# Rows of maxima on ScalarE's queue, the fillings and the inverse deviation moved, and four banks for the last batch's transposed scores

## The edit

ScalarE issues the transfer of the maxima right behind its copy, after a wait on that copy, instead of SyncE between two stacking transfers. The fillings are issued two batches sooner, behind batch 11 instead of batch 13; since more tokens are still to come there, they are twelve instead of eight. On GpSimd the inverse deviation of the second layer norm stands ahead of the store of the sorted rows. In the last batch, the odd chunks of the transposed scores go to `ps_s`, which is free by then, so that two chunks can be in work.

```diff
--- before.py
+++ after.py
@@ -115,7 +115,7 @@
         second_bits, second_mask = sb("second_bits", [P, 1]), sb("second_mask", [P, 1], I32)
         row_of = [sb(f"row_of{i}", [P, TJ], I32) for i in range(2)]
         n_so_far = sb("n_so_far", [P, 1])
-        FILL_BATCH = NB - 3
+        FILL_BATCH = NB - 5
         FILLS = (TS + (NB - 1 - FILL_BATCH) * S) // P
         fill_slot = sb("fill_slot", [P, FILLS], I32)
 
@@ -248,6 +248,10 @@
         CONSTS = 13
         TABLES = 7
 
+        def scores_t(b, c):
+
+            return ps_s if b.n == NB - 1 and c % 2 else ps_t
+
         def pipeline(step):
 
             for s in range(NB + LAGS):
@@ -304,13 +308,6 @@
                 for t in range(TT):
                     sp.dma_start(comb[b.pair][:, t, 2 * D:3 * D], rows_dram[b.n:b.n + 1, 3 * D:4 * D].to_broadcast([P, D])
                                  ).then_inc(last_in[b.pair], 16)
-
-            def load_maxima(b):
-
-                if b.off:
-                    return
-                sp.wait_ge(mt_ready, b.n + 1)
-                sp.dma_start(qs[b.third][R:RM, :, :], mx_rows[:]).then_inc(maxrows_in, 16)
 
             def stack(b, part, side, parts, stacked, ready, done):
 
@@ -362,7 +359,6 @@
             def step(at):
                 rest_of_weights(at(0))
                 stack_q(at(1), 0)
-                load_maxima(at(3))
                 stack_q(at(1), 1)
                 stack_k(at(1), 0)
                 stack_q(at(1), 2)
@@ -472,15 +468,21 @@
                 if c == 0:
                     pe.wait_ge(maxrows_in, 16 * (b.n + 1))
 
-                wait(pe, exp_done, CH * b.n + c)
+                dst = scores_t(b, c)
+                if b.n == NB - 1:
+                    wait(pe, exp_done, CH * b.n + max(c - 1, 0))
+                    if c == 1:
+                        pe.wait_ge(max_done, 2 * CH * NB)
+                else:
+                    wait(pe, exp_done, CH * b.n + c)
                 tile, h0, n = ST[c]
                 width = S - P * tile
                 a_bank = 512 // width
                 for h in range(n):
-                    pe.matmul(ps_t[:, h * width:(h + 1) * width], ks[b.third][0:RM, h0 + h, tile * P:(tile + 1) * P],
+                    pe.matmul(dst[:, h * width:(h + 1) * width], ks[b.third][0:RM, h0 + h, tile * P:(tile + 1) * P],
                               qs[b.third][0:RM, h0 + h, tile * P:S], start=h % a_bank == 0, stop=False)
                 for bank in range(2):
-                    mm = masked(ps_t[:, bank * 512:(bank + 1) * 512], a_bank, 0, past_b)
+                    mm = masked(dst[:, bank * 512:(bank + 1) * 512], a_bank, 0, past_b)
                 mm.then_inc(st_done, 1)
 
             def values(b, g, *users):
@@ -842,6 +844,8 @@
 
                 wait(act, maxrows_in, 16 * b.n)
                 act.activation(mx_rows[:], BANK["MT"][0:3 * NH, 0:P].bitcast(BF16), ACT.Copy).then_inc(mt_ready, 1)
+                act.wait_ge(mt_ready, b.n + 1)
+                act.dma_start(qs[b.third][R:RM, :, :], mx_rows[:]).then_inc(maxrows_in, 16)
 
             def exponentials(b, c):
                 if b.off:
@@ -853,7 +857,7 @@
 
                     act.wait_ge(w_lo, ALL_SPLITS)
                 tile, h0, n = ST[c]
-                act.activation((p0, p1)[tile][:, h0:h0 + n, :], ps_t[:].rearrange("p (h s) -> p h s", h=n), ACT.Exp, scale=SCALE).then_inc(exp_done, 1)
+                act.activation((p0, p1)[tile][:, h0:h0 + n, :], scores_t(b, c)[:].rearrange("p (h s) -> p h s", h=n), ACT.Exp, scale=SCALE).then_inc(exp_done, 1)
 
             def step(at):
                 exponentials(at(4), 4)
@@ -1444,8 +1448,8 @@
                 add_attn(at(5))
                 later_inverse(at(0))
                 q_third(at(1))
+                inverse_deviation(at(5), 1)
                 put_rows(at(6))
-                inverse_deviation(at(5), 1)
                 k_third(at(1))
                 number_rows(at(5))
                 h_low(at(0))
```

## What the kernel has to compute

```python
h = layernorm(x) * (1 + ca) + sa
q = h @ w_dq.T @ w_uq.T
k, v = split(h @ w_dkv.T @ w_ukv.T)                  # 16 heads of 16
attn = softmax(q @ k.T * SCALE + causal_mask) @ v
x = x + ga * (attn @ w_out.T)
h = layernorm(x) * (1 + cb) + sb
top = argmax(softmax(h @ Wg.T))                      # 0 or 1 for each token
y0 = gelu(h @ W0a.T + b0a) @ W0b.T + b0b
y1 = relu(h @ W1a.T + b1a) @ W1b.T + b1b
out = x + gb * where(top == 0, y0, y1)
```

## The kernel as it stood

| | |
|---|---|
| median of three runs | 626.19 us |
| the profiled execution | 626.41 us, its span 624.6 us |
| TensorE matmuls busy | 476.7 us, 76% |
| VectorE, ScalarE, GpSimd busy | 69%, 47%, 36% |
| TensorE idle before the transposed scores (line 480), until the transfer of the maxima | 48.6 us |
| copies of the maxima (line 844), 16 of them, start from .. to | 69.5 .. 429.4 us |
| GpSimd's issue of a store of sorted rows (line 1380), 32 of them | 1,012 ns each |
| 90 to 440 us: TensorE busy, its granted clock, share of the transfer engines | 299.55 us, 0.91, 0.59 |
| 440 to 475 us: TensorE busy, its granted clock, share of the transfer engines | 9.67 us, 0.75, 0.58 |

### Profiler output for the unedited kernel

One profiled execution on the slowest core, in us unless ns is written; L12 is line 12 of the kernel. 1 busy time (PEld: TensorE's weight loads), 2 busy tenths in 40 slices (PEclk: granted clock), 3 DMA queues, 4 the chain that ended last, 5 costly groups with the idle time before them and its releaser, 6 DMA issues. The chain is left out here.

```text
span 624.6 us, 11638 instructions
## 1 busy us (share of the span) xinstructions
PE 476.7 (76%) x4137; PEld 379.4 (61%) x4137; DVE 433.9 (69%) x988; ACT 291.4 (47%) x425; POOL 222.7 (36%) x241
## 2 busy tenths in 40 slices
PE   4733797797887977978979779798601899999960
PEld 3432575686675765856757568575401798889850
DVE  4565474686967968869679787686532479998980
ACT  2342264354544544545445535445400666767640
POOL 8312121223334234243342431422452005554565
PEclk9857797997988979989789898899965799999995
DMA  9579548457477475674574754732475924460111
GB/s 251 172 87 118 70 96 127 65 99 154 94 147 160 102 138 124 148 154 98 130 162 104 150 122 117 148 103 96 136 193 189 375 79 135 152 213 9 35 50 50
DMA packets 58376, 80.44 MB, mean 129 GB/s; under 512 B 6975, under 2 KB 47040, under 8 KB 58320
## 3 DMA queue, kind: packets, MB, share of 16 engines
q1 hardware_dynamic: 53392, 59.76, 45.3%
q0 software_dynamic: 4928, 19.95, 9.7%
HBM read 34.12 MB, written 20.53 MB: 87 GB/s over the span
## 5 line engine op out<-in xcount | busy, mean ns | idle before, releaser
L1105 DVE TENSOR_REDUCE mx<-ps_s 128x2 f32<-128x512 f32 (+1 forms) x192 | 124.0, 685 | 88.2 <-PE ps_s L440 87.4
L856 ACT ACTIVATE p_all<-ps_t 128x1024 f32<-128x1024 f32 x96 | 98.5, 1026 | 150.8 <-PE ps_t L440 150.7
L480 PE MATMUL ps_t<-qs,ks 99*128 99x256 bf16 (+1 forms) x512 | 63.5, 263 | 54.6 <-DMA qs<-mx_rows 48.6
L460 PE MATMUL ps_s<-ks,qs 96*128 96x256 bf16 (+1 forms) x512 | 79.6, 265 | 19.4 <-issue 9.8
L480 PEld LDWEIGHTS ps_t<-qs,ks 99*128 99x128 bf16 x512 | 42.6, 105 | 66.7 <-DMA qs<-mx_rows 48.0
L440 PE MATMUL ps_s<-future_b,ident_b 128*128 128x256 bf16 (+1 forms) x192 | 63.9, 333 | 0.0
L460 PEld LDWEIGHTS ps_s<-ks,qs 96*128 96x128 bf16 x512 | 40.6, 105 | 36.4 <-issue 22.8
L1356 POOL TENSOR_TENSOR comb<-z,xs 128x512 f32<-128x512 f32 x16 | 20.3, 1270 | 94.2 <-DVE z L1168 84.0
L440 PE MATMUL ps_t<-past_b,ident_b 128*128 128x256 bf16 (+1 forms) x192 | 49.2, 340 | 0.0
L1463 POOL TENSOR_TENSOR tile_rows<-tile_rows 128x512 f32<-128x512 f32 x18 | 26.3, 1463 | 62.1 <-DVE tile_rows L1288 62.0
L1400 POOL TENSOR_TENSOR h_lo<-h,h_hi 128x512 fp32r<-128x512 f32 x16 | 23.1, 1446 | 62.1 <-ACT h_hi L782 62.1
(11 more groups left out here) (205 smaller groups left out, 1260.3 us busy)
## 6 DMA issues: line engine op xcount, KB each, us to landing
qs<-parts_q SPq DMA_DIRECT2D x96, 128.0 KB
ks<-parts_k SPq DMA_DIRECT2D x96, 128.0 KB, 4.9
tile_rows<-sorted_scratch SPq DMA_DIRECT2D x9, 1026.0 KB, 12.2
rows<-mod_rows_scratch SPq DMA_DIRECT2D x16, 384.0 KB, 3.6
tile_rows<-sorted_scratch SPq DMA_DIRECT2D x9, 512.0 KB, 4.8
xs<-x SPq DMA_DIRECT2D x16, 256.0 KB, 4.9
comb<-mod_rows_scratch SPq DMA_DIRECT2D x32, 128.0 KB, 4.4
p_all<-wmod SPq DMA_DIRECT2D x1, 1024.0 KB, 6.6
```

The lines of the kernel that those rows point to most:

```text
L460: pe.matmul(ps_s[:, n * width:(n + 1) * width], qs[b.third][0:R, h, tile * P:(tile + 1) * P], ks[b.third][0:R, h, 0:width], start=n % a_ba ...
L480: pe.matmul(ps_t[:, h * width:(h + 1) * width], ks[b.third][0:RM, h0 + h, tile * P:(tile + 1) * P], qs[b.third][0:RM, h0 + h, tile * P:S], ...
L856: act.activation((p0, p1)[tile][:, h0:h0 + n, :], ps_t[:].rearrange("p (h s) -> p h s", h=n), ACT.Exp, scale=SCALE).then_inc(exp_done, 1)
L1105: dve.tensor_reduce(mx[:, tile, h0:h0 + n], ps_s[:, 512 * bank:512 * (bank + 1)].rearrange("p (h k) -> p h k", h=n), AX_X, ALU.max).then_i ...
```

## Forecast, written ahead of the run

TensorE's order, idle before the transposed scores for the maxima, was taken to set the attention stage's pace of 24.0 us per batch. 626 - 42 (steps) - 6 (end) - 2 (four banks) = 576 us, range 560 to 600.

## Measured

The kernel now needs 6.6% less time.

The kernel after the change took 584.7 us (median of four runs, 580.94 to 589.21) against 626.16 us before: 0.9343 of the time, 95% interval 0.9261 to 0.9425. The range of 560 to 600 us held it.

What follows compares the result with a forecast made beforehand.

Steps and rivals of the forecast that it cites:

- The wait for the maxima: TensorE's idle time before the transposed scores, 48.6 us in all; ScalarE's own issue was to remove about 3.2 us per batch.
- the half clock: TensorE's granted clock of 0.57 after the wait for the maxima; up to 2 us of such work per batch would go.
- 2.8 us net per batch: Attention stage: gain per batch after part comes back through later keys, stacks near the next scores, and full VectorE and transfers.
- the forecast of 42 us: Attention stage: the net gain of 2.8 us per batch, counted over 15 batches.
- The inverse deviation: On GpSimd, ahead of the sorted rows' store: the keys' third part leaves about 1.4 us later, giving back part of the gain.
- The end: Last batch's sums and stores: tail could shrink by 9 us, 6 kept because twelve sooner fillings delay sums and stores.
- The four banks: Transposed scores of the last batch, odd chunks in `ps_s`: saves about 2 us.
- The way to end slower: Late, slowed keys' stacks starve the next scores 4 us per batch against 3, fillings add 6: 640 us; slower, chance 0.02.

## Looking back

### Why the time was predicted rightly and its parts were not

**The main cause.** The change took 41.5 us off (626.2 to 584.7 us), by two things that help one another and one that works against them. With ScalarE's own issue of the maxima alone, the kernel took 605.5 us, 21.5 us less than before. With an unused tensor of 32 bytes alone, which shifts the attention tensors as the four more columns of the fillings' slots do, it took 610.3 us, 16.6 us less. With the two together it took 570.8 us, 57 us less. Putting the inverse deviation ahead of the store takes 15 us back: with it put back behind, the changed kernel took 569.3 us. The sooner fillings and the four banks together add nothing that can be told from noise (569.3 us with them, 570.8 us without).

**The total: partly luck.** The forecast of 576 us, with a range of 560 to 600 us, held the measured 584.7 us, but the sum had no term for the layout. Own issue, inverse deviation and four banks with the old layout and late fillings took 611.8 us, outside the range.

**The wait for the maxima: right.** The prediction said that 3.2 us of wait per batch would go, with the half clock behind it. The 48.6 us of wait, 3.0 us per batch, fell to 3.1 us in all, and TensorE's granted clock was 1.00 in the stretch of the transposed scores where it had been 0.57. With SyncE still issuing the maxima, but ahead of the stacking transfers, that wait went too, and the kernel took 615.7 us, half the gain of ScalarE's issue.

**"2.8 us net per batch": right in size for 14 steps, wrong in its make-up.** The pace of these steps fell by 2.68 us. But with the own issue alone it fell by 1.7 us only, since the first scores of the next step then waited 2.4 us for the stacked queries and keys, at full transfer engines. The prediction did say that stacks would land near the next scores, but allowed for all that comes back only 0.4 us per batch (3.2 less 2.8), or up to 2.4 us with the time at half clock counted in full. Of the 3.0 us of wait that went, the own issue kept 1.7, so at least 1.3 us came back, and the inverse deviation took 1.2 to 1.4 us more: at least 2.5 us together. The layout made up for it. In the fifteenth step, which the forecast of 42 us counted in, the time became 12.1 us longer, so that the 15 steps brought 25.4 us.

**The layout: missed.** The prediction read the larger `FILLS` as four more fillings, not as a size that moves every tensor behind it. Before, `qs0` started at byte 47,840, 224 bytes past a multiple of 256; after, at 47,872, a multiple of 256. A kernel before with 32 unused bytes there took 610.3 us, one with 64 unused bytes, 32 bytes past a multiple of 256, took 627.4 us, as before. Packets of 1,024 bytes took 73.7 ns in the mean instead of 86.9 ns before and 87.6 ns with 64 bytes. With the own issue all packets are longer, but the shift again makes them shorter, 87.8 ns instead of 99.1 ns, and TensorE's wait for the stacks fell from 2.4 to 1.3 us per batch. So the shift is worth more there: the pace falls from 22.90 us to 20.66 us, a gain of 2.24 us per batch, against 1.06 us without the own issue. Of the 3.6 us by which the first copy came sooner, the shift alone gives 1.6 us (67.9 instead of 69.5 us); the rest stays open. The Trainium skill, DMA: Bandwidth & Descriptors, section How a descriptor splits into AXI transactions, says that a transaction must start at a multiple of 256 bytes, and that bytes ahead of the descriptor's start still cost beats. The kernels at 0 and at 224 bytes past such a multiple agree with it in direction (73.7 and 86.9 ns); the one at 32 bytes past it does not: my estimate by the page is 33 beats against 32 and 39, but it measured 87.6 ns and no gain. The measurement decides for this kernel: a start at a multiple of 256 is fast, the two others are equally slow. Whether any multiple of 64 would do was not tried, nor which tensor's place it is, nor whether reading or writing counts.

**The inverse deviation: its delay about right, its price too small.** The prediction had the third part of the keys leave GpSimd about 1.4 us later, partly hidden. In the step shown it was 1.7 us (5.0 instead of 3.3 us behind the queries' part), as the store waited behind an inverse deviation that itself waited 1.82 us for the statistics. But next to nothing of it was hidden: the pace lost 1.2 to 1.4 us per batch (21.93 against 20.55 us with early fillings, 21.87 against 20.66 us with late ones), and the kernel 15 us.

**The end: 8 us forecast (6 and 2 for the four banks), nothing came.** From the last copy of the maxima on, the stage did become 11.0 us shorter; in it, the last batch's sum to the last store shrank from 14.4 to 8.6 us. But the twelve fillings, issued two batches sooner, fell into a step full of matmuls, the one that ends with the last copy. That step took 27.5 us instead of 15.4 us. With fillings late and the layout kept, it took 15.3 us and the whole kernel 581.0 us against 584.7 us. In the other kernel with early fillings, the one with the inverse deviation put back, it took 25.9 us; in the eight kernels with late fillings, the one before among them, 15.3 to 15.8 us. The prediction had counted the fillings only as a delay of GpSimd's own sums and stores. What stood still instead were TensorE, ScalarE and VectorE, TensorE even between matmuls of one projection with no wait between them. That the early fillings do it is shown; by what path is not. The Trainium skill, Runtime: NRT & Kernel Launch, section Instruction fetch mechanics, says that each engine's sequencer brings its next block of instructions through a transfer queue of its own; that such transfers were held up by the fillings' packets would fit, but no run here shows it. The trace has two packets of the instruction queues between 383 and 393 us: one of 16,384 bytes took 1.14 us, against 1.15 us in the mean of all of that size, and one of 8,192 bytes took 0.31 us. So the packets themselves were not slow, and how long they waited before they started the trace does not show.

**The four banks: 2 us forecast, not told apart.** With late fillings, own issue and the shifted layout, the fifteenth copy of the maxima to the last store takes 57.2 us with the four banks and the inverse deviation ahead of the store, and 61.0 us with neither; no run with late fillings has one of them alone.

**The way to end slower: it came in part.** It had the stacks starve the first scores for 4 us per batch; they did so for 1.8 us in the changed kernel, from 100 to 360 us. The 640 us of this rival do not follow from its terms: 1 us more for each of 15 batches and 6 us for the fillings make 647 us.

### What to carry to other kernels

When an engine waits for a small transfer that stands behind large ones, issue it where its data is made; then look at once for the wait that is next, for part of what the first step gains is handed on to it, and two cures that look small alone can be worth more together. Before crediting a change to its code, compare where the tensors lie: a size changed by a few columns moves everything behind it, and an unused tensor of the same size in the old kernel tells in one run what that is worth. Small work of an in-order engine should stand behind whatever is ready sooner.

### What the runs showed of the hardware

- With the stacks and the parts that they are copied from at multiples of 256 bytes, packets of 1,024 bytes took 73.7 ns in the mean and the kernel 610.3 us; 224 bytes past such a multiple it was 86.9 ns and 627.0 us, 32 bytes past it 87.6 ns and 627.4 us, with the same instructions.
- While twelve indirect stores of 128 rows each were issued, with the transfer engines 0.93 to 1.01 busy from 386 to 397 us, TensorE's matmuls of one group ran about 1.4 us apart, ScalarE stood 11.26 us, and one step became 12 us longer.
- ScalarE's issue of a transfer took 0.73 us, SyncE's of the same one 0.76 us. In the step shown, ScalarE's issue ended at 286.30 and its next work, which waited for TensorE, started at 286.40.
- The granted clock was 1.00 from 292 to 300 us, 0.85 from 300 to 304 and 0.72 from 304 to 308 us, with a wait of 2.3 us that ended at 302.31. From 100 to 360 us it was 0.94 with waits for the stacks of 2.4 us in the mean, and 0.99 with waits of 1.3 us.
